# Query halves with four gaps instead of seven, and one wait for a group's four squares

## The chip, the cores and the metric

The kernel runs on one core of one Trainium2 chip. A core has TensorE (PE; its weight loads are shown apart as PEld), VectorE (DVE), ScalarE (ACT), GpSimd (POOL) and SyncE (SP). They run side by side and are ordered by semaphores: an instruction raises a counter when it is done, another waits for a value. The metric is the device time of one execution in microseconds, lower is better; the time before is 2617.41 us, the median of 3 runs (2613.95 to 2622.27).

## What is computed

One block of a graph network over 6250 nodes of 256 features: a sum over 100000 edges, an attention over all nodes whose softmax is replaced by its second-order expansion, a projection, and then a layer of 16 experts of which each node takes two. Cut to the part that matters:

```
xn = layernorm(x)
msgs = edge_weight[:, None] * xn[dst];  gnn = segment_sum(msgs, src)       # 100000 edges
q, k, v of 8 heads of 32;  qn, kn normalized
y = 0.5 * einsum('bhni,bhnj,bhije->bhne', qn, qn, kv_mod)                  # quadratic in q
  + scale**2 * einsum('bhnd,bhde->bhne', qn, kv) + scale**4 * vsum         # linear and constant
mix = (y[1:] / y[0]) @ Wproj.T + bproj                                     # numerator over denominator
x = x + gnn + mix;  x = x + experts(layernorm(x))
```

The quadratic term is computed as squares: a query is multiplied by fixed selections (sums of two of its elements), the results are squared, and the squares are multiplied by a table made from the keys and values.

## The kernel before

Four stages follow each other: the edges are sorted by node; the keys and values of 49 tiles of 128 nodes are summed up; the queries are answered; the experts run. The change touches the third stage, which the profile shows from about 1014 to 1827 us.

**The query stage.** The 49 tiles go in 13 batches of up to four (512 columns, the last batch has one tile). Each batch has two halves, c = 0 and 1, of four heads each: 26 halves, numbered z. I call an even and the odd half behind it a block; there are 12 blocks of full width. A half does on TensorE: turn_q (L1918, four transposes of the queries into PSUM, that ScalarE copies and squares in L955 and L956); four groups g of select and answer; one product R (L1967) from which VectorE makes dterm (L1500); one product den (L1974) from which VectorE makes rden (L1508) and then four reciprocals (L1514); and answer_rest (L1946, L1947), the linear part. select(z, g) (L1928) is four matmuls of 32 rows, one for each head, into four PSUM banks; ScalarE squares each bank (L969) into feat[g % 2]; answer(z, g) (L1939) is four matmuls with 32 output columns each, that add the squares' products into ps_Y. After the last answer VectorE makes oT (L1519), and when both halves of a batch have theirs, proj (L1823, two of them in a batch, each for two node tiles) multiplies by the projection weights.

**The edges.** Between these steps stand edge units, 440 in all, of which the key stage does the first 172 and each half of the query stage 11 (PER). A unit is two tiles of 128 edges. GpSimd gathers their rows of xn from HBM (L775, twice per unit, into 12 buffers, so six units ahead; it waits for the matmuls of the unit that used the buffer). ScalarE writes a square distance for a group q of four tiles (offsets, L915, four instructions), VectorE turns it into weights (L1361), four units ahead of their use. TensorE multiplies both tiles (L1811) into one of two PSUM buffers; VectorE adds the result to the node's rows (L1372; L1380 for a proj). PSUM buffer p % 2 is taken again only when the addition of unit p-2 is done (semaphore s_add). The DVE, ACT, PE and POOL programs each hold their own written order, and each engine executes it in that order: what stands behind a waiting instruction waits too. In VectorE's order the weights of a unit stand directly ahead of its addition, for every second unit.

**The order before.** gap_edges cuts the 11 units of a half into seven pieces (L102 to L109): 2, 2, 1, 2, 1, 2 and 1. pair_order (L112) gives each unit and each proj its place. Every one of the four matmuls of a select waits for the square that last read its bank, and every one of an answer for its own square; ScalarE waits for each select matmul by itself. The last answer of a half stands at the half's end, ahead of the first select of the next. The next half's transposes stand behind answer_rest, and ScalarE's order has one group of offsets ahead of its copy of them and one behind.

## Time and profile before

| | |
|---|---|
| median of 3 runs | 2617.41 us (2613.95 to 2622.27) |
| profiled execution, own time | 2606.09 us |
| its span | 2604.3 us |
| TensorE busy | 1992.8 us, 77% |
| VectorE busy | 1524.1 us, 59% |
| ScalarE busy | 1106.7 us, 42% |
| GpSimd busy | 1411.7 us, 54% |
| mean granted TensorE clock | 0.873 of full speed |

Busy shares are means over stages with different limits. What the change is worth must be read in the query stage. A matmul's end in the trace is modelled, and one 32-bit matmul of the program stands as two MATMUL rows. "issue" is waiting for which the profile shows no cause; "remote" or "another core or an unknown queue" is a wait whose releaser the profile could not name: on one core, a signal that came at no recorded instruction's end.

### The profile page before, as it was taken

Reading aid. Unit: us, or ns where it says so; the run is one execution under the profiler, and the core shown is the slowest. Engines: PE = TensorE matmul, PEld = TensorE weight load, DVE = VectorE, ACT = ScalarE, POOL = GpSimd, SP = SyncE. Lnnn points to the kernel's source line nnn. Section 1 sums busy time; section 2 is a strip of 40 time slices with the busy share of each in tenths; the row PEclk is TensorE's granted clock in tenths of the full one; section 3 lists DMA queues with packets and bytes.
Section 4 is the critical chain, followed back from the end, with each engine's and each line's share of the span. In section 5 each row is a group of like instructions: output and inputs, shape, how many; then the busy total and the mean of one; then the engine's idle time right before and its main releaser. Section 6 shows DMA issues by size and latency. Waiting matters only on the chain.

```text
span 2604.3 us, 43360 instructions
## 1 busy us (share of the span) xinstructions
PE 1992.8 (77%) x12034; PEld 1307.8 (50%) x12035; DVE 1524.1 (59%) x3810; ACT 1106.7 (42%) x3117; POOL 1411.7 (54%) x1315
## 2 busy tenths in 40 slices
PE   4656767699888887988888888888554799999940
PEld 3434543355545454444444444434443788888840
DVE  6988888788888885444443444444444334333338
ACT  3635552233333332444444444444442344444433
POOL 1263343577777774666666666665355355533333
PEclk9768878799999998999999889999555899999985
DMA  7300001233333232333333333359454455555564
GB/s 277 132 28 23 29 28 25 73 89 89 88 89 91 87 89 62 91 97 94 96 97 92 94 94 95 98 93 90 143 182 155 88 93 95 94 95 95 93 186 163
DMA packets 163353, 254.66 MB, mean 98 GB/s; under 512 B 27025, under 2 KB 123667, under 8 KB 163188
## 3 DMA queue, kind: packets, MB, share of 16 engines
q0 software_dynamic: 66864, 150.75, 25.0%
q1 hardware_dynamic: 93364, 99.37, 12.4%
q10 hardware_dynamic: 2960, 2.57, 0.3%
q8 instruction: 75, 1.23, 0.2%
q14 instruction: 90, 0.74, 0.1%
HBM read 188.61 MB, written 63.98 MB: 97 GB/s over the span
## 4 chain that ended last, share of the span: by engine, by line
PE 38%; another core or an unknown queue 7%; issue 6%; DVE 5%; ACT 3%; DMA 1%; SPq 1%; DVEq 0%; POOL 0%; ACTq 0%; POOLq 0%
PE bqk L2071 8%; PE bank L2051 8%; PE b L1811 8%; PE bank L1928 3%; PE bqk L1939 3%; PE b L1823 2%; PE bank L2011 1%; ACT big L915 1%; PE b L2041 1%; DVE big L1598 1%; ACT big L969 1%; PE b L2002 1%; PE bqk L1967 1%; DVE st L1136 1%
## 5 line engine op out<-in xcount | busy, mean ns | idle before, releaser
L775 POOL DMA_INDIRECT big<-xn_dram,big x880 | 904.6, 1028 | 461.2 <-issue 227.2
L1811 PE MATMUL b<-big 128*128 128x256 f32 x1760 | 502.2, 414 | 110.1 <-DVE acc L1372 57.5
L1811 PEld LDWEIGHTS b<-big 128*128 128x128 f32 x1760 | 330.4, 202 | 330.8 <-issue 144.0
L1372 DVE TENSOR_TENSOR acc<-acc,b 128x256 f32 x440 | 182.4, 415 | 263.1 <-PE b L1811 118.3
L804 POOL DMA_INDIRECT sum_dram<-mid,idxy x113 | 175.3, 1551 | 277.4 <-ACT mid L1043 207.5
L915 ACT ACTIVATE big<-big 128x128 f32<-128x128 f32 x880 | 279.0, 401 | 16.8 <-DVE big L1350 15.9
L2071 PE MATMUL bqk<-big,mid 128*128 x896 | 221.2, 390 | 28.4 <-issue 27.6
L1361 DVE SCALAR_TENSOR_TENSOR big<-big 128x512 f32<-128x512 f32 x220 | 151.5, 689 | 154.3 <-ACT big L915 144.8
L2051 PEld LDWEIGHTS bank<-late,mid 128*128 128x128 f32 x1808 | 221.5, 193 | 5.8
L969 ACT ACTIVATE big<-bank 128x512 f32<-128x512 f32 (+1 forms) x208 | 105.6, 576 | 279.2 <-PE bank L1928 168.7
L2051 PE MATMUL bank<-late,mid 128*128 128x128 f32 x1808 | 222.0, 276 | 0.0
L2071 PEld LDWEIGHTS bqk<-big,mid 128*128 128x128 f32 x896 | 161.0, 189 | 66.1 <-issue 47.7
L1687 DVE TENSOR_TENSOR mid<-bqk,mid 128x256 f32<-128x256 f32 x112 | 47.5, 425 | 239.2 <-PE bqk L2071 193.7
L1861 PE MATMUL bqk<-big,mid 128*128 128x512 f32 (+1 forms) x392 | 146.5, 517 | 13.3 <-ACT mid L919 13.2
L1038 ACT ACTIVATE late<-b 128x256 f32<-128x256 f32 x114 | 43.7, 383 | 264.8 <-PE b L2041 264.8
L784 POOL DMA_INDIRECT z_dram<-mid,idxz x98 | 97.7, 997 | 89.0 <-DVE idxz L1584 56.8
L1928 PE MATMUL bank<-big 32*128 32x512 f32 (+1 forms) x832 | 136.7, 675 | 3.4 <-issue 1.4
L1049 ACT ACTIVATE mid<-bank,b1c 128x128 f32<-128x128 f32 x452 | 128.8, 368 | 22.2 <-issue 13.9
L928 ACT ACTIVATE big<-bqk 128x256 f32<-128x256 f32 x49 | 18.8, 384 | 262.1 <-DVE big L1407 254.2
L1861 PEld LDWEIGHTS bqk<-big,mid 128*128 128x128 f32 x392 | 72.8, 196 | 108.9 <-issue 71.1
L1667 DVE COPY mid<-big 128x1024 f32 x115 | 87.8, 764 | 67.1 <-issue 61.1
L1390 DVE TENSOR_TENSOR big<-big 128x512 f32<-128x512 f32 x200 | 126.5, 684 | 0.0
(330 smaller groups left out, 3454.5 us busy)
## 6 DMA issues: line engine op xcount, KB each, us to landing
big<-w SPq DMA_DIRECT2D x32, 512.0 KB
mid<-z_dram SPq DMA_DIRECT2D x114, 130.0 KB, 2.1
mid<-b SPq DMA_DIRECT2D x113, 128.0 KB
big<-xn_dram,big POOLq DMA_INDIRECT x880
sum_dram<-mid SPq DMA_DIRECT2D x19, 640.0 KB, 13.8
big<-sum_dram SPq DMA_DIRECT2D x18, 640.0 KB, 8.6
acc<-x_pad SPq DMA_DIRECT2D x10, 640.0 KB, 6.5
xn_dram<-big SPq DMA_DIRECT2D x9, 640.0 KB, 3.2
```

The costliest lines, as they stand in the source:

```text
L775: pool.indirect_dma_start(out=gx[t % GB], out_offset=None, in_=xn_dram, in_offset=bass.IndirectOffsetOnAxis(ap=dstA[:, t:t + 1], axis=0)). ...
L804: pool.indirect_dma_start(out=sum_dram[t % 2], in_=yo[t % 4], in_offset=None, out_offset=bass.IndirectOffsetOnAxis(ap=idxy[t % 4][:, 0:1], ...
L915: act.activation(wd[t % (2 * EB)], iotaP, ACT.Square, scale=-1.0, bias=locA[:, t:t + 1]).then_inc(s_off, 1)
L969: act.activation(feat[g % 2][h][:, 0:n], bank[h][:, 0:n], ACT.Square).then_inc(s_feat, 1)
L1049: a = act.activation(hT[k % 2][:, c, :], ps_hT[k % 2][:, c * P:(c + 1) * P], ACT.Relu, bias=b1c[:, ds(ex * FC + c, 1)])
L1361: v.scalar_tensor_tensor(out=mine, in0=mine, scalar=0.0, in1=wA[:, 4 * q:4 * q + 4].unsqueeze(2).broadcast_to([P, 4, P]), op0=ALU.is_equal ...
L1372: v.tensor_tensor(mine, mine, ps_pair[p % 2][:, 0:C], ALU.add).then_inc(s_add, 1)
L1811: a = pe.matmul(ps_pair[p % 2][:, 0:C], wd[t % (2 * EB)], gx[t % GB], start=(j == 0), stop=(j == 1))
L1861: a = pe.matmul(bqk[:, lo:hi], xT[s % 2][:, c, :], wqkv[:, c, lo:hi], start=(c == 0), stop=(c == 1))
L1928: pe.matmul(bank[h][:, 0:n], sel[D * h:D * (h + 1), g, :], qT[z % 2][D * h:D * (h + 1), 0:n], start=True, stop=True).then_inc(s_sel, 1)
L2051: a = pe.matmul(ps_hT[k % 2][:, f * P:(f + 1) * P], w1c[k % 2][:, c, f * P:(f + 1) * P], zT[k % 2][:, c, :], start=(c == 0), stop=(c == 1))
L2071: a = pe.matmul(ps_y2[k % 2], hT[k % 2][:, c, :], w2s[:, ds(ex, 1), c, :].rearrange("p o f -> p (o f)"), start=(c == 0), stop=(c == FC - 1))
```

## The change

- A half has four gaps. The units of a gap are 2, 2, 3 and 4 in an even half, 3, 3, 2 and 3 in an odd one (CUTS). In a gap TensorE does select of group g+1, then answer of group g, then edge units; a proj stands behind the units of gaps 0 and 1. answer(z, 3) stands in the next half, behind its first select.
- One wait ahead of a select for all four squares of the group before, one ahead of an answer for its four squares, and on ScalarE one for the four select matmuls and one for the four answer matmuls that last read the buffers. The matmuls and squares raise their semaphores as before.
- turn_q of the next half stands directly behind answer(z, 1) and ahead of answer_rest; ScalarE copies it directly behind the squares of group 2.
- ScalarE's offsets of a gap stand behind the squares of the gap's group, the first of them one gap earlier.
- VectorE does dterm first in a half, ahead of the units of gap 0, and spreads the reciprocals over gaps 2 and 3.

Number and size of the matmuls, squares, additions, gathers and transfers are the same.

```diff
--- before.py
+++ after.py
@@ -99,14 +99,14 @@
     return KP + PER * z
 
 
-GAPS = 7
+CUTS = [(0, 2, 4, 7, 11), (0, 3, 6, 8, 11)]
 
 
 def gap_edges(z):
 
     first, n = first_edge(z), first_edge(z + 1) - first_edge(z)
-    cut = [first + -(-i * n // GAPS) for i in range(GAPS + 1)]
-    return [range(cut[i], cut[i + 1]) for i in range(GAPS)]
+    cut = [first + -(-c * n // CUTS[z % 2][-1]) for c in CUTS[z % 2]]
+    return [range(cut[i], cut[i + 1]) for i in range(4)]
 
 
 def pair_order():
@@ -114,9 +114,9 @@
     order = [("edge", e) for e in range(KP)]
     for z in range(2 * NQB):
         for i, gap in enumerate(gap_edges(z)):
+            order += [("edge", e) for e in gap]
             if i < 2 and z and z % 2 == 0:
                 order.append(("proj", QB * (z // 2 - 1) + 2 * i))
-            order += [("edge", e) for e in gap]
     order.append(("proj", NK - 1))
     return {what: i for i, what in enumerate(order)}
 
@@ -955,38 +955,35 @@
                 act.activation(qT[z % 2][:, 0:n], ps_X[:, 0:n], ACT.Copy)
                 act.activation(sqq[z % 2][:, 0:n], ps_X[:, 0:n], ACT.Square).then_inc(s_qTc, 1)
 
+            def asked(z, g):
+
+                if z == 2 * NQB:
+                    return []
+                return [e // 2 + 2 for e in gap_edges(z)[g] if e % 2 == 0]
+
             def query_half(z):
 
                 n = P * width(z // 2)
-                mine = [e // 2 + 2 for e in range(first_edge(z), first_edge(z + 1)) if e % 2 == 0]
 
                 def features(g):
+                    act.wait_ge(s_sel, 16 * z + 4 * g + 4)
+                    if 16 * z + 4 * g >= 8:
+                        act.wait_ge(s_ym, 16 * z + 4 * g - 4)
                     for h in range(4):
-                        m = 16 * z + 4 * g + h
-                        act.wait_ge(s_sel, m + 1)
-                        if m >= 8:
-                            act.wait_ge(s_ym, m - 7)
                         act.activation(feat[g % 2][h][:, 0:n], bank[h][:, 0:n], ACT.Square).then_inc(s_feat, 1)
 
-                def ahead(i):
-                    for q in mine[i:i + 1]:
+                for g in range(4):
+                    features(g)
+                    if g == 2 and z < 2 * NQB - 1:
+                        turn_q(z + 1)
+                    for q in asked(z, g)[1:]:
                         offsets(q)
-
-                ahead(0)
-                features(0)
-                ahead(1)
-                features(1)
-                ahead(2)
-                features(2)
-                ahead(3)
-                if z < 2 * NQB - 1:
-                    turn_q(z + 1)
-                ahead(4)
-                features(3)
-                for i in range(5, len(mine)):
-                    ahead(i)
+                    for q in (asked(z, g + 1) if g < 3 else asked(z + 1, 0))[:1]:
+                        offsets(q)
 
             turn_q(0)
+            for q in asked(0, 0)[:1]:
+                offsets(q)
             for z in range(2 * NQB):
                 query_half(z)
 
@@ -1095,6 +1092,10 @@
 
                 n[0] += 1
                 ins.then_inc(s_dve, 1)
+                return base[0] + n[0]
+
+            def marked():
+
                 return base[0] + n[0]
 
             def need(k):
@@ -1494,26 +1495,30 @@
                     if a == 0 and b and j < width(b - 1):
                         collect_proj(QB * (b - 1) + j)
 
-                next_proj(0)
-                edges(0)
+                def inverse(j):
+                    if j < width(b):
+                        cols = slice(P * j, P * (j + 1))
+                        mark(v.reciprocal(rden[:, cols], rden[:, cols]))
+
                 v.wait_ge(s_R, z + 1)
                 v.scalar_tensor_tensor(out=dterm[:, 0:n], in0=ps_X[:, 0:n], scalar=gvec[a], in1=qT[a][:, 0:n],
                                        op0=ALU.add, op1=ALU.mult).then_inc(s_t, 1)
-                next_proj(2)
-                edges(1)
-                edges(2)
+                edges(0)
+                next_proj(0)
                 v.wait_ge(s_den, z + 1)
                 if z:
                     v.wait_ge(s_o, z)
                 v.tensor_scalar(rden[:, 0:n], ps_X[:, 0:n], SCALE ** 4 * N, None, ALU.add).then_inc(s_denr, 1)
+                edges(1)
+                next_proj(2)
+                v.wait_ge(s_denr, z + 1)
+                inverse(0)
+                edges(2)
+                inverse(1)
+                inverse(2)
                 edges(3)
-                v.wait_ge(s_denr, z + 1)
-                for j in range(QB):
-                    if j < width(b):
-                        cols = slice(P * j, P * (j + 1))
-                        at = mark(v.reciprocal(rden[:, cols], rden[:, cols]))
-                    if j:
-                        edges(3 + j)
+                inverse(3)
+                at = marked()
                 v.wait_ge(s_ym, 16 * (z + 1))
                 need(at)
                 v.scalar_tensor_tensor(out=oT[b % 2][a][:, 0:n], in0=ps_Y[:, 0:n], scalar=cvec[a], in1=rden[:, 0:n],
@@ -1921,10 +1926,9 @@
             def select(z, g):
 
                 n = P * width(z // 2)
+                if z or g:
+                    pe.wait_ge(s_feat, 16 * z + 4 * g)
                 for h in range(4):
-                    m = 16 * z + 4 * g + h
-                    if m >= 4:
-                        pe.wait_ge(s_feat, m - 3)
                     pe.matmul(bank[h][:, 0:n], sel[D * h:D * (h + 1), g, :], qT[z % 2][D * h:D * (h + 1), 0:n],
                               start=True, stop=True).then_inc(s_sel, 1)
 
@@ -1934,8 +1938,8 @@
                 n = P * width(b)
                 if g == 0 and z:
                     pe.wait_ge(s_o, z)
+                pe.wait_ge(s_feat, 16 * z + 4 * g + 4)
                 for h in range(4):
-                    pe.wait_ge(s_feat, 16 * z + 4 * g + h + 1)
                     pe.matmul(ps_Y[D * h:D * (h + 1), 0:n], m2T[c][:, g, D * h:D * (h + 1)], feat[g % 2][h][:, 0:n],
                                   start=(g == 0), stop=(g == 3), skip_group_check=True).then_inc(s_ym, 1)
 
@@ -1962,33 +1966,32 @@
 
                 pe.wait_ge(s_qTc, z + 1)
                 select(z, 0)
+                if z:
+                    answer(z - 1, 3)
+                pe.matmul(ps_X[:, 0:n], gram[c], qT[c][:, 0:n], start=True, stop=True).then_inc(s_R, 1)
+                edges(0)
                 next_proj(0)
-                edges(0)
-                pe.matmul(ps_X[:, 0:n], gram[c], qT[c][:, 0:n], start=True, stop=True).then_inc(s_R, 1)
                 select(z, 1)
-                next_proj(2)
-                edges(1)
                 answer(z, 0)
-                edges(2)
                 pe.wait_ge(s_t, z + 1)
                 pe.matmul(ps_X[:, 0:n], blk, dterm[:, 0:n], start=True, stop=True).then_inc(s_den, 1)
-                edges(3)
+                edges(1)
+                next_proj(2)
                 select(z, 2)
                 answer(z, 1)
-                edges(4)
-                answer_rest(z)
                 if z < 2 * NQB - 1:
                     turn_q(z + 1)
+                answer_rest(z)
+                edges(2)
                 select(z, 3)
-                edges(5)
                 answer(z, 2)
-                edges(6)
-                answer(z, 3)
+                edges(3)
 
             pe.wait_ge(s_mom, 1)
             turn_q(0)
             for z in range(2 * NQB):
                 query_half(z)
+            answer(2 * NQB - 1, 3)
             proj(NK - 1)
```

Three places show how the instructions move. In these rows `bank` is the four select banks, `bqk` at L1939/L1943 is ps_Y and elsewhere ps_X, `b` the two PSUM buffers of the units; two L1811 (L1816) rows make one unit, and its first names the waits.

TensorE, end of an odd half and start of the next even one, in the kernel before:

```order
L1939 MATMUL bqk<-mid,big 32x512 [waits s_feat] x4
L1928 MATMUL bank<-big 128x512 [waits s_feat,s_qTc]
L1928 MATMUL bank<-big 128x512 [waits s_feat] x3
L1823 MATMUL b<-big 128x256 [waits s_add,s_o]
L1823 MATMUL b<-big 128x256 x3
L1811 MATMUL b<-big 128x256 [waits s_gath4,s_d,s_add]
L1811 MATMUL b<-big 128x256
L1811 MATMUL b<-big 128x256 [waits s_gath5,s_add]
L1811 MATMUL b<-big 128x256
L1967 MATMUL bqk<-big 128x512
```

and the same place in the changed kernel:

```order
L1932 MATMUL bank<-big 128x512 [waits s_feat,s_qTc]
L1932 MATMUL bank<-big 128x512 x3
L1943 MATMUL bqk<-mid,big 32x512 [waits s_feat]
L1943 MATMUL bqk<-mid,big 32x512 x3
L1971 MATMUL bqk<-big 128x512
L1816 MATMUL b<-big 128x256 [waits s_gath4,s_d,s_add]
L1816 MATMUL b<-big 128x256
L1816 MATMUL b<-big 128x256 [waits s_gath5,s_add]
L1816 MATMUL b<-big 128x256
L1828 MATMUL b<-big 128x256 [waits s_add,s_o]
L1828 MATMUL b<-big 128x256 x3
```

The half's last answer went from ahead of the next select to behind it; R and two units now stand between that answer and the proj that waits for oT (s_o).

TensorE, from answer_rest to the first unit whose buffer hangs on ScalarE's copy of the transposes, even half, before:

```order
L1946 MATMUL bqk<-big 128x512
L1947 MATMUL bqk<-big 128x512
L1918 MATMUL bqk<-ident,big 128x128 [waits s_denr]
L1918 MATMUL bqk<-ident,big 128x128 x3
L1928 MATMUL bank<-big 128x512 [waits s_feat] x4
L1811 MATMUL b<-big 128x256 [waits s_gath0,s_d,s_add]
L1811 MATMUL b<-big 128x256
L1811 MATMUL b<-big 128x256 [waits s_gath1,s_add]
L1811 MATMUL b<-big 128x256
L1939 MATMUL bqk<-big 32x512 [waits s_feat] x4
L1811 MATMUL b<-big 128x256 [waits s_gath2,s_d,s_add]
L1811 MATMUL b<-big 128x256
```

and after (an answer and the gap's first unit stand ahead of the unit that hangs on it, behind these rows):

```order
L1923 MATMUL bqk<-ident,big 128x128 [waits s_denr]
L1923 MATMUL bqk<-ident,big 128x128 x3
L1950 MATMUL bqk<-big 128x512
L1951 MATMUL bqk<-big 128x512
L1816 MATMUL b<-big 128x256 [waits s_gath2,s_d,s_add]
L1816 MATMUL b<-big 128x256
L1816 MATMUL b<-big 128x256 [waits s_gath3,s_add]
L1816 MATMUL b<-big 128x256
L1816 MATMUL b<-big 128x256 [waits s_gath4,s_d,s_add]
L1816 MATMUL b<-big 128x256
L1932 MATMUL bank<-big 128x512 [waits s_feat]
L1932 MATMUL bank<-big 128x512 x3
```

The transposes moved ahead of answer_rest, and three units stand behind it instead of a select.

VectorE at the same half boundary as the first place, before (TENSOR_LOAD and ISA read the number of the node tile for the next addition):

```order
L1372 TENSOR_TENSOR acc<-acc,b 128x256
L1519 SCALAR_TENSOR_TENSOR mid<-bqk,big 128x512 [waits s_dve,s_ym]
L1380 TENSOR_TENSOR acc<-acc,b 128x256 [waits s_add,s_pair]
L1380 TENSOR_TENSOR acc<-acc,b 128x256 [waits s_add]
L1361 SCALAR_TENSOR_TENSOR big<-big 128x512 [waits s_off]
```

and after, at a boundary from an even to an odd half:

```order
L1373 TENSOR_TENSOR acc<-acc,b 128x256
L1501 RECIPROCAL big<-big 128x128
L1524 SCALAR_TENSOR_TENSOR mid<-bqk,big 128x512 [waits s_dve,s_ym]
L1504 SCALAR_TENSOR_TENSOR big<-bqk,big 128x512 [waits s_R]
L1369 TENSOR_LOAD late
```

oT (L1519, now L1524) is followed by dterm, and the half's first addition stands behind both.

## Rows read from the trace of the kernel before

**Rows 1.** The page's chain that ended last, by engine.

```profile
PE 38%; another core or an unknown queue 7%; issue 6%; DVE 5%; ACT 3%; DMA 1%; SPq 1%; DVEq 0%; POOL 0%; ACTq 0%; POOLq 0%
```

**Rows 2.** Windows of one block each: start:end, us, busy by engine (count), PEclk, DMA share, GB/s.

```profile
1410.00:1477.00 67.00, 54.83 (x251) 26.99 (x249) 27.17 (x49) 30.53 (x79) 43.21 (x44) 0.90 0.33 95
...
sum 813.20, PE 688.15 PEld 347.80 DVE 346.75 ACT 382.18 POOL 517.11; mean PE 52.93 PEld 26.75 DVE 26.67 ACT 29.40 POOL 39.78
```

**Rows 3.** Groups in the query stage, GpSimd: count | busy, mean ns | idle before, releasers.

```profile
L775 POOL DMA_INDIRECT big<-xn_dram,big x524 | 517.1, 987 | 293.7 <-issue 123.2 <-PE b L1811 100.6 <-remote 69.9
```

**Rows 4.** Timeline: start, us, instruction, [idle before <- releaser]; one gather, and the squares of a group.

```profile
1430.47 0.95 POOL L775 DMA_INDIRECT big<-xn_dram,big  x1 [0.30 <-issue]
...
1428.88 2.06 ACT L969 ACTIVATE big<-bank 128x512 f32<-128x512 f32 x4 [6.54 <-PE bank L1928]
```

**Rows 5.** Waits, 1010 to 1780 us: engine line <- releaser: us in total, times, longest.

```profile
DVE big L1361 <- ACT big L915: 140.0, 42, 5.6
...
ACT big L955 <- remote: 88.8, 15, 7.4
...
PE b L1811 <- DVE acc L1372: 55.0, 26, 5.6
```

**Rows 6.** Timeline of TensorE, an even half from its transposes on.

```profile
1432.48 0.60 PE L1918 MATMUL bqk<-ident,big 128*128 128x128 f32 x4
...
1436.44 1.07 PE L1939 MATMUL bqk<-big 128*32 128x512 f32 x8
1441.66 2.07 PE L1811 MATMUL b<-big 128*128 128x256 f32 x4 [4.16 <-DVE acc L1372]
1443.66 1.73 PE L1939 MATMUL bqk<-mid,big 128*32 128x512 f32 x8
```

**Rows 7.** Timeline of SyncE, ScalarE and VectorE at the same place.

```profile
1438.09 0.37 SPq L612 DMA_DIRECT2D big<-w  x1
1438.09 0.60 ACT L955 ACTIVATE big<-bqk 128x512 f32<-128x512 f32 x1 [6.00 <-remote]
...
1439.06 1.27 ACT L915 ACTIVATE big<-big 128x128 f32<-128x128 f32 x4
...
1440.37 0.69 DVE L1361 SCALAR_TENSOR_TENSOR big<-big 128x512 f32<-128x512 f32 x1 [4.19 <-ACT big L915]
...
1441.18 0.42 DVE L1372 TENSOR_TENSOR acc<-acc,b 128x256 f32 x1
```

**Rows 8.** Timeline of TensorE, split steps and units behind each other.

```profile
1427.72 1.14 PE L1928 MATMUL bank<-big 32*128 32x512 f32 x8
1428.79 1.07 PE L1939 MATMUL bqk<-mid,big 128*32 128x512 f32 x8
1429.79 1.14 PE L1811 MATMUL b<-big 128*128 128x256 f32 x4
1430.76 1.02 PE L1946 MATMUL bqk<-big 128*128 128x512 f32 x2
...
1446.39 2.00 PE L1811 MATMUL b<-big 128*128 128x256 f32 x8
1448.23 1.02 PE L1967 MATMUL bqk<-big 128*128 128x512 f32 x2
...
1450.25 2.00 PE L1811 MATMUL b<-big 128*128 128x256 f32 x8
1452.18 1.07 PE L1939 MATMUL bqk<-big 128*32 128x512 f32 x8
```

**Rows 9.** Timeline at the end of a half and where TensorE waited for oT.

```profile
1445.55 0.75 DVE L1519 SCALAR_TENSOR_TENSOR big<-bqk,big 128x512 f32<-128x512 f32 x1 [0.84 <-PE bqk L1939]
...
1449.85 0.74 DVE L1500 SCALAR_TENSOR_TENSOR big<-bqk,big 128x512 f32<-128x512 f32 x1
...
1478.95 3.59 PE L1823 MATMUL b<-big 128*128 128x256 f32 x8 [2.81 <-DVE big L1519]
```

**Rows 10.** Timeline of TensorE, a stop of another length.

```profile
1594.40 1.30 PE L1811 MATMUL b<-big 128*128 128x256 f32 x4 [2.25 <-issue]
```

## Prediction, made before the changed kernel was run

> **What bounds the kernel now.** I read the page's chain first [rows 1]: TensorE holds 38%, VectorE 5%, and 7% is a signal whose sender the profile could not name. The chain mixes stages, so I then cut the query stage into windows of one block [rows 2]. Their sum is 813.20 us; without the 16 us from 1811 to 1827, the batch of one tile, the twelve full blocks take 797.20 / 12 = 66.4 us each. In the block at 1410 TensorE is busy 54.83 of 67 us at a granted clock of 0.90, VectorE 27.17, ScalarE 30.53. So TensorE leads, but it stands still for 12 us of a block and runs for a while at the lower of its two clock levels. GpSimd issues 44 gathers in a block. One that waits for nothing takes 0.95 us behind 0.30 us of issue [rows 4], 1.25 together, and 44 of them 55.0 us: that is the floor that the gathers set, 11.4 us under the block of today, and GpSimd indeed still waits 100.6 us for units and 69.9 us for unnamed signals [rows 3].
>
> Who stops TensorE says the view of waits [rows 5]: the addition L1372 (55.0 us in 26 waits, the longest 5.6). VectorE in turn waits 140.0 us for ScalarE's offsets L915, and ScalarE 88.8 us in 15 waits in front of its copy of the transposes, L955, for a signal that is unnamed. The timeline shows that as one chain [rows 6, 7]. The transposes start at 1432.48 and are through by their record at 1433.08, yet ScalarE starts L955 only at 1438.09, after 6.00 us idle, and SyncE, which waits for the same semaphore, issues its transfer at the same 1438.09. So TensorE's signal was 5 us late for two engines alike, while TensorE's own records go on to 1437.51. What comes late then runs down the written orders: copy and square, offsets at 1439.06, weights L1361 at 1440.37, addition at 1441.18, and TensorE, whose two PSUM buffers are full, starts its unit at 1441.66 after 4.16 us idle. It runs 2.07 us where the same unit has 1.14 [rows 8], and the answer behind it 1.73 instead of 1.07. The reader is to see two things: the price of the late signal (4.16 us idle, and from 1441.66 to the answer's end at 1445.39 3.7 us at half clock, of which 1.8 are lost), and that a step hangs on it only because it is the next one in an order. I counted eleven such places, one in nearly every even half. What makes TensorE's signals late no row tells; I have to forecast with that unknown.
>
> **The change part by part.**
>
> *The transposes earlier, more units behind them.* Before, between the transposes and the unit that stopped stood select, two units and an answer: 1432.48 to 1437.51, 5.0 us. Now it is transposes 0.5, answer_rest 1.7, three units 2.7, select 1.07, answer 1.00 and one unit 0.97: 8.0 us (the starts in [rows 8] give 1.07, 1.00 and 0.97; a second unit behind the first adds 0.87, since two take 1448.23 - 1446.39 = 1.84). The chain from L955 to the addition is as long as before: copy and square 1.0, one group of offsets 1.3, weights 0.7, addition 0.4. So the unit meets the same late signal with 3.0 us more cover, and 4.16 us idle become 1.2. Eleven times 3.0 is 33 us. The half-clock spell of 1.8 us goes too if the shorter stop leaves the clock up. After a stop of 2.25 us a unit took 1.30 us, nearer to the record of 1.14 that a unit at full clock has than to 2.07 [rows 8, 10], so the spell could go whole (20 us). Bounds: nothing, if the late signal comes at a place as bare as this one, and 53 us, if it stays here and the clock stays up. I take 40: the 33, and a third of the 20, since the two other stops of a block still lower the clock.
>
> *Fewer excursions between full and split array.* A unit behind a select of 32 rows or an answer of 32 columns takes 0.97 us, one behind another unit 0.87, and two units with such a split step behind them take 1452.18 - 1450.25 = 1.93 instead of 1.84 [rows 8]: 0.1 us lost behind a split step and 0.1 ahead of it, while an answer directly behind a select costs nothing more. I take 0.2 us for each excursion. A half has six before and four now (each select is followed by an answer): 0.4 us times 25 halves, -10 us. Bounds 0 and -20. The Trainium skill, "TensorEngine Tiling (Array Packing)", Key Properties, says that changing the tiling mode drains the engine. By that the count of mode changes matters, 14 before and 12 now in a half, since select and answer split the array in different ways. In sum that would be -5 instead of -10; the rows show no extra time between a select and an answer that follow each other (1.07 us from one start to the next), so I stay with my count.
>
> *One wait for four squares.* The select waits for the last square instead of the first. ScalarE does the four in 2.06 us [rows 4], and between a select and the next stand at least an answer, R or den, and two units, 1.00 + 0.86 + 1.84 = 3.7 us on top of the select's own 1.07. They begin 1428.88 - 1427.72 = 1.16 us behind the select's start, so they are done after 3.2 us. Cover: those units. Cost 0; if it is gone (ScalarE held in offsets) at most the 2.06 us of a group. On ScalarE the single waits take out short instructions that the idle time hides: 0.
>
> *The last answer in the next half, dterm first.* VectorE now stands at oT until the next half's select and the last answer are done; nothing else can pass it: dterm, the weights and the first addition. From the end T of that answer: oT starts 0.16 later, as at 1445.55, and takes 0.75, dterm 0.74 [rows 9], weights 0.69, addition 0.42, handovers 0.2: T + 3.0. TensorE does R (0.86) and two units (1.84) in 2.7 us, then its buffers are full. Cost 0.3 us in each of 25 halves, +8. Bounds: 0, since the old order too had a stop here (2.81 us once, where proj waited for oT [rows 9], and R and two units now stand in between), and +15. The proj gains nothing when oT is late, because it needs the first addition's buffer, which comes 2 us behind oT.
>
> *Reciprocals, gathers, weights.* VectorE has 27 of 67 us to do: the four reciprocals lie in its idle time, 0. Units now come in lots of up to four; at 2.50 us of gathers for each unit and six units ahead, a lot of four and the next of three are covered by the buffers, as select, answer and R stand between: 0.
>
> Sum against the profiled execution's own 2606.09: -40 - 10 + 8 = -42, so 2564. The median of the runs lies 11.3 us above that execution; the predicted time is 2564 + 11 = 2575 us.
>
> **Rivals.**
>
> *The late signal is hidden nearly everywhere.* If more cover shortens all three long stops of a block, the gathers become the bound: at most 11.4 us times 12 = 137 us, 2480. For: GpSimd's 170 us of waits, and VectorE and ScalarE under half busy. Against: a late result of a unit holds VectorE's addition in any order, and two buffers cover only one more unit. Two thirds of it would be 91 us: 2526.
>
> *Late signals find another bare place.* The stop at the transposes goes, one of the same size comes elsewhere; what stays is -10 + 8. Time 2615. For: at 1478.95 and 1594.40 TensorE stood without the transposes having a part. Against: the eleven places are the same ones of the program.
>
> *Slower: VectorE held at oT.* If the late stretch falls on the last answer, oT waits 5 us, and TensorE has only R and two units. From T: addition done at T + 5 + 0.91 + 0.74 + 0.69 + 0.45 = T + 7.8, TensorE full at T + 2.7, a stop of 5.1 us. In the old order, from an even to an odd half, TensorE had a select, two units, R and another select (5.0 us), and no dterm ahead of the addition (T + 7.1): 2.1 us. That is 3.0 us more and 1.8 at half clock in each of 12 boundaries, +58 us, with the gain at the transposes gone: 2673 if always, 2645 if in half of the blocks. It decides as soon as the last answer's signal is more than about 2 us late. For: VectorE did wait for it, and TensorE for VectorE, at 1478.95. The Trainium skill, "TensorE: Matmul & The Clock Gate", Architectural detail, calls the queues of ScalarE and VectorE strictly first in, first out, so nothing behind oT would slip past it; the row of 1478.95 agrees.
>
> **Numbers.** Forecast 0.42, its own range 2555 to 2608; hidden nearly everywhere 0.18; another bare place 0.15; held at oT 0.25. What measurement can tell from no change is 0.3%, 7.9 us. Faster by more is 0.42 + 0.18 = 0.60, within it 0.15, slower 0.25. The range of 8 in 10 takes in half of the large gain and the milder half of the loss: 2520 to 2645.
>
> **What would show it.** In the profile after: waits of ScalarE at L955 well under 88.8 us and TensorE's waits for the addition under 55.0 us; blocks of 63 us instead of 66.4; the granted clock of a block above 0.90 to 0.92. Wrong in its first step if L955 still waits as long and TensorE stops as long behind it. The split steps: TensorE's busy time in a block 1 us lower at equal clock. The last answer: oT's waits longer than before, and TensorE's stops behind it 0.3 us; if they are 3 us or more, the slower rival holds. If GpSimd has next to no waits for units left and a block is near 56 us, it is the large gain.

## The result: 1.5% slower, and the profile after

| | before | after |
|---|---|---|
| median of the runs, side by side | 2615.70 us (10 runs) | 2655.42 us (9 runs) |
| ratio, 95% interval | | 1.0147 [1.0126, 1.0168] |
| profiled execution, own time | 2606.09 us | 2654.58 us |
| query stage in it | 813.2 us | 862.9 us |

The forecast was 2575 us, 1.6% faster. The time lies just over the upper end of the range (2645), and of the rivals "VectorE held at oT" comes nearest to what happened. The stage is 49.7 us longer and the profiled execution 48.5: the whole loss is in the query stage. Without the batch of one tile, taken at 16 us as before, a block takes (862.9 - 16) / 12 = 70.6 us; it was 66.4.

The windows of the changed kernel (start:end, us, busy of PE, PEld, DVE, ACT and POOL with counts, granted clock, DMA share, GB/s), the stage and one block:

```profile
1008.70:1871.60 862.90, 668.59 (x3210) 342.38 (x3210) 339.62 (x623) 388.42 (x990) 514.12 (x524) 0.89 0.36 88
1403.60:1475.12 71.52, 54.47 (x256) 27.93 (x257) 28.06 (x52) 32.00 (x81) 43.58 (x44) 0.86 0.31 89
```

Against [rows 2] no engine has much more to do: TensorE is busy 54.47 us where it was 54.83, and VectorE and ScalarE have 1 to 1.5 us more. TensorE stands still 17.0 us instead of 12.2, and the granted clock is 0.86 instead of 0.90. So what is to be found is a wait. It is to be read from the view of waits of the changed kernel, 1010 to 1800 us (engine, line <- releaser: us in total, times, longest):

```profile
ACT big L973 <- remote: 120.1, 20, 8.0
...
PE b L1816 <- DVE acc L1373: 98.9, 30, 8.7
...
PE b L1828 <- DVE acc L1373: 62.4, 11, 7.4
DVE big L1524 <- remote: 54.7, 10, 7.2
DVE mid L1524 <- remote: 54.6, 10, 7.2
...
ACT big L955 <- remote: 9.4, 8, 1.3
```

Read from below. The copy of the transposes (L955) waits 9.4 us where it waited 88.8 [rows 5]: that part of the change did its work. VectorE's waits for ScalarE's offsets, 140.0 us before [rows 5], are down to 2.0 us, and that alone made nothing faster. In their place VectorE waits 109.3 us in 20 waits at oT (L1524) for a signal whose sender is unnamed (13.2 us before), and TensorE waits 161 us for additions; before, its waits for VectorE, additions and oT together, were 73.1 us in the same window. The two stops of the block, in the timeline of VectorE and of TensorE (start, us, instruction, [idle before <- releaser]):

```profile
1465.39 0.42 DVE L1373 TENSOR_TENSOR acc<-acc,b 128x256 f32 x1 [1.83 <-remote]
1465.73 0.95 DVE L1501 RECIPROCAL big<-big 128x128 f32<-128x128 f32 x1
1473.12 0.75 DVE L1524 SCALAR_TENSOR_TENSOR big<-bqk,big 128x512 f32<-128x512 f32 x1 [6.44 <-remote]
1473.82 0.75 DVE L1504 SCALAR_TENSOR_TENSOR big<-bqk,big 128x512 f32<-128x512 f32 x1
1474.64 0.42 DVE L1373 TENSOR_TENSOR acc<-acc,b 128x256 f32 x1
...
1436.94 3.75 PE L1828 MATMUL b<-big,mid 128*128 128x256 f32 x8 [7.28 <-DVE acc L1373]
...
1446.32 1.97 PE L1828 MATMUL b<-big,mid 128*128 128x256 f32 x8
...
1462.46 1.07 PE L1943 MATMUL bqk<-mid,big 128*32 128x512 f32 x8
1463.46 1.13 PE L1971 MATMUL bqk<-big 128*128 128x512 f32 x2
1464.43 1.03 PE L1816 MATMUL b<-big 128*128 128x256 f32 x4
1465.87 1.13 PE L1816 MATMUL b<-big 128*128 128x256 f32 x4 [0.41 <-issue]
1475.12 2.07 PE L1816 MATMUL b<-big 128*128 128x256 f32 x4 [8.12 <-DVE acc L1373]
```

The last answer (L1943) ends by its record at 1463.53. VectorE is free at 1466.68 and starts oT at 1473.12, 9.6 us after that end. dterm stands behind it although its product R (L1971) was there at 1464.6 by its record, and the addition behind dterm. TensorE has done the two units that its two PSUM buffers allow at 1467.0 and stops for 8.12 us; then it runs the next unit in 2.07 us instead of 1.13. The proj at 1436.94 is the same picture at the other half boundary: 7.28 us idle, and 3.75 us for what takes 1.97 at full clock (1446.32). The two stops make 15.4 us of the block's 17.0.

GpSimd's timeline over the same stretch, with one row of ScalarE's (the squares, L973) put among them, shows when late signals come free:

```profile
1463.00 1.38 POOL L775 DMA_INDIRECT big<-xn_dram,big  x1 [0.30 <-issue]
1464.69 0.96 POOL L775 DMA_INDIRECT big<-xn_dram,big  x1 [0.30 <-issue]
...
1467.21 0.96 POOL L775 DMA_INDIRECT big<-xn_dram,big  x1 [0.30 <-issue]
1468.16 2.06 ACT L973 ACTIVATE big<-bank 128x512 f32<-128x512 f32 x4 [4.46 <-remote]
1468.47 0.96 POOL L775 DMA_INDIRECT big<-xn_dram,big  x1 [0.30 <-issue]
1469.73 0.96 POOL L775 DMA_INDIRECT big<-xn_dram,big  x1 [0.30 <-issue]
1470.99 0.96 POOL L775 DMA_INDIRECT big<-xn_dram,big  x1 [0.30 <-issue]
1474.12 0.95 POOL L775 DMA_INDIRECT big<-xn_dram,big  x1 [2.17 <-remote]
```

Gather follows gather until 1471.95; then GpSimd stops, and 1.2 us later VectorE has its signal. The oT of 1401.57 started 1.14 us after the end of a gather followed by 2.16 us of rest, that of 1434.46 1.85 us after one followed by 2.19 us. In the kernel before, L955 at 1438.09 [rows 7] started 0.4 us after the gather that ended at 1437.70, and the next came at 1439.94. These four late signals came free in a pause of GpSimd, as did 18 of the 20 at oT in all. But it is no rule: the squares of 1468.16, 5.6 us behind the end of their select (1462.53), were released while gathers followed each other, and of the 59 unnamed waits of VectorE and ScalarE over 3 us in this window 27 ended like that, outside of any rest of GpSimd over 1 us (15 of 43 in the kernel before).

The semaphores' own times in the trace, which the timeline doesn't print, say more. TensorE's signals reach the others singly while the gathers run: those of the select at 1465.30, 1466.69, 1468.10 and 1468.14, those of the last answer at 1469.52, 1470.25, 1471.67 and 1473.09, most of them 1.4 us apart. Behind the last of these the next three come within 0.9 us, and in the kernel before eleven came from 1438.07 to 1439.91, ten of them within 0.45 us. So the answer's signals stand behind those of the select that the change put ahead of it.

Theory G is therefore: **TensorE's signals come late, one after another, while GpSimd's gathers follow each other, and catch up when it rests.** What a late signal costs then depends on what stands behind it in the order of the waiting engine.

### The profile page after: what moved, and what is told of

It reads as the page before. It is cut to its first block, busy times and chain, and to the rows that moved or that the text cites. A ratio compares the mean times of both kernels' runs of the same rounds, so it can differ in the third digit from the quotient of the medians.

```text
span 2652.8 us, 43054 instructions
## 1 busy us (share of the span) xinstructions
PE 1973.6 (74%) x12034; PEld 1305.7 (49%) x12035; DVE 1516.6 (57%) x3810; ACT 1113.6 (42%) x3117; POOL 1403.3 (53%) x1315
## 4 chain that ended last, share of the span: by engine, by line
PE 39%; another core or an unknown queue 9%; DVE 6%; issue 5%; ACT 1%; DVEq 1%; DMA 1%; SPq 1%; POOL 0%; POOLq 0%; ACTq 0%
PE bqk L2074 8%; PE bank L2054 7%; PE b L1816 7%; PE bank L1932 4%; PE bqk L1943 3%; PE b L1828 2%; PE bank L2014 1%; PE bqk L1977 1%; DVE acc L1373 1%; PE b L2044 1%; DVEq L1369 1%; DVE big L1603 1%; PE bqk L1950 1%; DVE big L1501 1%
## 5 line engine op out<-in xcount | busy, mean ns | idle before, releaser
L775 POOL DMA_INDIRECT big<-xn_dram,big x880 | 888.6, 1010 | 529.5 <-issue 231.1
L1816 PE MATMUL b<-big 128*128 128x256 f32 x1760 | 483.5, 409 | 131.8 <-DVE acc L1373 108.8
L1816 PEld LDWEIGHTS b<-big 128*128 128x128 f32 x1760 | 334.1, 202 | 291.5 <-DVE acc L1373 161.7
L2074 PEld LDWEIGHTS bqk<-big,mid 128*128 128x128 f32 x896 | 161.1, 189 | 66.0 <-issue 48.1
L973 ACT ACTIVATE big<-bank 128x512 f32<-128x512 f32 (+1 forms) x208 | 102.3, 578 | 209.3 <-remote 135.2
L973 ACT ACTIVATE mid<-bank 128x512 f32<-128x512 f32 (+1 forms) x208 | 102.2, 577 | 170.5 <-PE bank L1932 123.5
L1866 PE MATMUL bqk<-big,mid 128*128 128x512 f32 (+1 forms) x392 | 144.9, 513 | 13.2 <-ACT mid L919 12.4
L784 POOL DMA_INDIRECT z_dram<-mid,idxz x98 | 98.6, 1006 | 88.8 <-DVE idxz L1589 58.3
L1046 ACT ACTIVATE mid<-bank,b1c 128x128 f32<-128x128 f32 x452 | 129.2, 368 | 22.1 <-issue 11.4
L1932 PE MATMUL bank<-big 32*128 32x512 f32 (+1 forms) x832 | 131.0, 704 | 3.2 <-ACT big L956 1.2
```

The source lines that it names most:

```text
L775: pool.indirect_dma_start(out=gx[t % GB], out_offset=None, in_=xn_dram, in_offset=bass.IndirectOffsetOnAxis(ap=dstA[:, t:t + 1], axis=0)). ...
L973: act.activation(feat[g % 2][h][:, 0:n], bank[h][:, 0:n], ACT.Square).then_inc(s_feat, 1)
L1046: a = act.activation(hT[k % 2][:, c, :], ps_hT[k % 2][:, c * P:(c + 1) * P], ACT.Relu, bias=b1c[:, ds(ex * FC + c, 1)])
L1816: a = pe.matmul(ps_pair[p % 2][:, 0:C], wd[t % (2 * EB)], gx[t % GB], start=(j == 0), stop=(j == 1))
L1866: a = pe.matmul(bqk[:, lo:hi], xT[s % 2][:, c, :], wqkv[:, c, lo:hi], start=(c == 0), stop=(c == 1))
L1932: pe.matmul(bank[h][:, 0:n], sel[D * h:D * (h + 1), g, :], qT[z % 2][D * h:D * (h + 1), 0:n], start=True, stop=True).then_inc(s_sel, 1)
```

## The experiments

Ratios are to the kernel before, run on the same chip in the same batch, with 95% intervals. The kernel before took 2645 to 2649 us in the batches below, and 2616 in the one above, so times of different batches are compared by their ratios only, and differences of some 10 us between the waits of two profiles prove little.

### Which part of the change costs

**The changed kernel, its last answer back at the half's end** (a1):

```diff
                 select(z, 0)
-                if z:
-                    answer(z - 1, 3)
...
                 edges(3)
+                answer(z, 3)
```

> The changed kernel with the last answer of a half back at the half's end, ahead of the next half's first select; all else as changed. Theory H (VectorE is held at oT because the last answer stands behind the next select and its signal comes late): oT's waits fall from 109 us (20 waits, profile after) to under 50, TensorE's waits for additions from 161 us to under 90, and 30 to 60 us come back: ratio to before 0.992 to 1.004. Rival S (TensorE's signals are late wherever TensorE issues without a pause, and the pause only moves): the waits at oT shrink but others grow, ratio 1.008 to 1.018.

Measured: 1.0033 [1.0004, 1.0063]. 1.1 of the 1.5% are given back, some 30 us, but 0.3% of loss stays, though the transposes are earlier in it too. The time is as theory H had it, the waits are not: VectorE still waits 73.6 us at oT for unnamed signals (under 50 expected), TensorE 140.5 us for additions (under 90 expected), and ScalarE's unnamed waits in its larger group of squares are 201.1 us (120.1 in the changed kernel). That the delays move to other places, as rival S has it, is in this profile too.

**The changed kernel, VectorE's oT behind dterm and the additions of the next half's first gap** (a2):

```diff
+                edges(0)
+                if z:
+                    finish(z - 1)        # wait for the last answer, then oT
...
-                v.wait_ge(s_ym, 16 * (z + 1))
-                need(at)
-                v.scalar_tensor_tensor(out=oT[b % 2][a][:, 0:n], ...).then_inc(s_o, 1)
+                ready.append(marked())
```

> The changed kernel with VectorE's oT moved behind dterm and the additions of the next half's gap 0; TensorE's order as changed. Theory H: VectorE frees both PSUM buffers before it waits for the last answer, so the stop of 8 us ahead of the half's second or third unit goes in the odd halves; in the even ones proj still waits for oT. Ratio to before 0.990 to 1.005. Rival S: the first addition waits for its own late signal, which comes behind the answer's in the same order, so nothing is gained: 1.010 to 1.020.

Measured: 1.0145 [1.0095, 1.0195], no better than the changed kernel, as rival S had it. Its waits, 1010 to 1800 us:

```profile
PE b L1826 <- DVE acc L1373: 101.3, 34, 8.2
DVE big L1515 <- remote: 97.0, 19, 7.2
...
PE b L1838 <- DVE big L1492: 26.3, 5, 7.2
...
PE b L1838 <- DVE mid L1492: 16.2, 3, 6.8
```

The additions are no longer behind oT, but they are behind dterm (L1515), and dterm now waits 97.0 us in 19 waits for the signal of its product R, which stands in TensorE's order right behind the answer. The proj (L1838) waits 42.5 us for oT (L1492) besides. Moving one waiting instruction put the next one in its place.

**The kernel before, with the last answer behind the next select and nothing else** (b1):

```diff
                 select(z, 0)
+                if z:
+                    answer(z - 1, 3)
                 next_proj(0)
...
                 edges(6)
-                answer(z, 3)
```

> The kernel before with one edit: the last answer of a half stands behind the next half's first select, as in the changed kernel; seven gaps, waits for each square, transposes and VectorE's order as before. Theory H: this edit carries the loss: oT waits grow from 30 us to 80 or more, ratio 1.010 to 1.025. Rival S: the edit by itself costs little, 0.998 to 1.006, because the loss comes from the long stretches of TensorE work without a pause.

Measured: 1.0148 [1.0098, 1.0197]. This edit alone makes as much loss as the whole change has, 39 us. Its waits, 1010 to 1800 us:

```profile
PE b L1811 <- DVE acc L1372: 65.0, 21, 5.8
...
DVE big L1519 <- remote: 32.7, 8, 5.3
...
PE b L1823 <- DVE mid L1519: 27.3, 5, 6.0
PE b L1823 <- DVE big L1519: 24.9, 5, 5.9
DVE mid L1519 <- remote: 22.6, 5, 5.5
```

In the kernel before, oT waited 13.2 us for unnamed signals; here it is 55.3, less than the 80 expected. And the loss takes a way of its own: in this order the proj (L1823) stands directly behind the moved answer, and TensorE waits 52.2 us for oT there, in 10 waits, where it waited 8.3 before; its waits for additions are next to unchanged (65.0 against 57.3). In the changed kernel R and two units stand in between, and TensorE stops for the additions instead. So b1 shows that an answer in that place costs, and a1 what it costs in the changed kernel's own order.

**The kernel before, with the transposes earlier and nothing else** (b2):

```diff
+                if z < 2 * NQB - 1:
+                    turn_q(z + 1)
                 edges(4)
                 answer_rest(z)
-                if z < 2 * NQB - 1:
-                    turn_q(z + 1)
```

ScalarE copies them directly behind the squares of group 2, as in the changed kernel.

> The kernel before with one edit: the next half's transposes stand directly behind answer 1, ahead of a unit and of answer_rest, and ScalarE copies them directly behind the squares of group 2. By the prediction's first term this alone gives 33 to 53 us: ratio 0.980 to 0.988, with L955's waits for unnamed signals down from 88.8 us to under 20. Rival S: L955's waits go, but the late signal shows at the next unit instead; ratio 0.995 to 1.003.

Measured: 0.9927 [0.9901, 0.9953], 19 us of 2645, between the two ranges expected. The edit moves the transposes ahead of one unit and answer_rest only, so their cover is not quite that of the changed kernel. Its waits:

```profile
ACT big L969 <- remote: 132.6, 35, 13.1
DVE acc L1372 <- remote: 106.2, 30, 6.1
...
PE b L1811 <- DVE acc L1372: 35.1, 22, 6.0
ACT big L955 <- remote: 15.2, 9, 5.6
```

L955 lost 74 us of waiting (88.8 in [rows 5]) and TensorE 22 (57.3 before in this window). Most of the late signals now meet other instructions: with its smaller group (45.6) ScalarE's squares have 178.2 us of unnamed waits (98.3 before), the additions 106.2 (87.8).

**The kernel before, with one wait for a group and nothing else** (b3):

```diff
+                if z or g:
+                    pe.wait_ge(s_feat, 16 * z + 4 * g)
                 for h in range(4):
-                    if m >= 4:
-                        pe.wait_ge(s_feat, m - 3)
```

with the like on the answers, and on ScalarE ahead of the squares.

> The kernel before with one edit: one wait for the four matmuls or squares of a group, on TensorE and ScalarE, in place of one for each; order, gaps and signals as before. The prediction put it at 0: ratio 0.997 to 1.003. Rival W (the single waits let select and answer of a group overlap ScalarE's squares one by one, and the change took that away): a select waits for the last square, 1.003 to 1.010.

Measured: 0.9955 [0.9936, 0.9974]. A gain of 12 us where the forecast had none.

**The same, and one signal for the four matmuls of a select, the four of an answer and the four squares** (c1):

```diff
                 for h in range(4):
-                    pe.matmul(bank[h][:, 0:n], ...).then_inc(s_sel, 1)
+                    a = pe.matmul(bank[h][:, 0:n], ...)
+                a.then_inc(s_sel, 1)
```

> As b3_one_wait, and each group also raises its semaphore once, behind its last matmul or square, not four times. Theory T (TensorE's signals are delivered one by one, about 1.42 us apart while gathers are issued without a pause, so the late time grows with the number of signals): a block has 64 fewer TensorE signals, waits for unnamed signals fall by half or more, ratio 0.93 to 0.98. Rival D (the delay comes from somewhere else and is as long for one signal as for four): 0.997 to 1.004.

Measured: 0.9925 [0.9899, 0.9950]. The interval overlaps that of b3 (0.9955), and L955 still waits 88.7 us for unnamed signals: so signals stay late with 48 fewer of TensorE's select and answer signals in a block (the expectation miscounts them as 64), and theory T's large gain is refuted.

### What makes the signals late

**Gathers replaced by SyncE's transfers of the same bytes**, 128 consecutive rows each, in the changed kernel and in the kernel before (g1). The sums over edges are then not those of the edges; all else is computed.

```diff
-                pool.indirect_dma_start(out=gx[t % GB], out_offset=None, in_=xn_dram,
-                                        in_offset=bass.IndirectOffsetOnAxis(ap=dstA[:, t:t + 1], axis=0)
-                                        ).then_inc(s_gath[t // 2 % (GB // 2)], 16)
+                sp.dma_start(gx[t % GB], xn_dram[P * (t % NK):P * (t % NK + 1), :]
+                             ).then_inc(s_gath[t // 2 % (GB // 2)], 16)
```

> The changed kernel with the gathers of the edge units replaced by plain transfers of as many bytes: SyncE issues 128 rows of xn that lie one behind the other, to the same buffers under the same waits; GpSimd does nothing in this stage. The rows are not those of the edges, so the sums over edges are left out in this sense. Theory G (GpSimd's issue of indirect transfers is what holds TensorE's signals): the waits for unnamed signals at oT and at ScalarE's squares nearly vanish and a block takes 50 to 58 us instead of 71.5. Rival M (moving 32 KB-row transfers into SBUF holds them, whoever issues): signals stay late, blocks within 5 us of 71.5. Rival A (TensorE's array itself is slower than its records say): as M, late signals stay.

> The same replacement in the kernel before. Theory G: L955's 6 us waits vanish, a block takes 50 to 58 us instead of 66.4, and the two kernels come within 1% of each other. Rivals M and A: 6 us waits stay, and the changed kernel stays 1 to 2% slower than this one.

Measured: changed kernel 0.9011 [0.8987, 0.9035], 2383.8 us; kernel before 0.9065 [0.9035, 0.9094], 2398.1 us. One block each from a transpose to the next but one, first that of the changed kernel with direct transfers:

```profile
1287.14:1336.53 49.39, 49.19 (x261) 25.98 (x257) 27.93 (x51) 31.80 (x81) 0.00 (x0) 1.00 0.43 129
```

and that of the kernel before with them:

```profile
1296.71:1347.07 50.36, 49.99 (x258) 26.27 (x257) 28.13 (x52) 31.14 (x80) 0.00 (x0) 1.00 0.43 127
```

TensorE is busy for all but 0.20 and 0.37 us of a block at the full granted clock, and from 1010 to 1600 us no wait is for an unnamed signal. More bytes are moved at a time than with the gathers (129 GB/s against 89 in the block above), so the amount of traffic is not what delays signals, and TensorE is not slow by itself. The sign of the change seems to turn too: with prompt signals it is 0.6% faster than the kernel before (2383.8 / 2398.1, two runs each, intervals that touch), and its block is 0.97 us shorter. 0.80 us of that is less busy time of TensorE with as many matmuls at the same clock. The replacement also takes away the floor of 55 us a block that the gathers set, so not all of the 9 to 10% is the price of late signals.

**The moved last answer, without gathers** (g2): b1 with the same replacement.

> The kernel before with the last answer behind the next half's select (1.0148 with GpSimd's gathers), and the gathers replaced by SyncE's transfers of 128 consecutive rows, so that the sums over edges are not those of the edges. The same replacement gave 0.9065 in the kernel before. If the moved answer costs only because TensorE's signals come late while GpSimd gathers (theory G): 0.9065 to 0.909. If the order costs by itself, VectorE standing at oT in each of 25 halves whatever the signals: 0.9065 + 0.0148, 0.921.

Measured: 0.9096 [0.9065, 0.9128], 0.3% above the kernel before with direct transfers, with intervals that overlap; the same edit cost 1.48% beside the gathers. The order alone costs 0.3% or nothing. What VectorE waits for at oT in this kernel, 1010 to 1600 us:

```profile
DVE big L1524 <- PE bqk L1944: 15.8, 12, 1.6
DVE mid L1524 <- PE bqk L1944: 14.6, 11, 1.6
```

These are waits for the answer itself, 1.3 us on the average, and none is for an unnamed signal.

**Every second unit gathered by GpSimd, the others moved by SyncE, in the changed kernel** (h1). For half of the units the sums over edges are not those of the edges.

```diff
             for t in range(2 * EP):
+                if t // 2 % 2:
+                    continue
                 if t >= GB:
```

> The changed kernel with GpSimd's gathers for every second unit only; the other units' two transfers come from SyncE as 128 consecutive rows, so the sums over edges are not those of the edges. All transfers direct gave 0.9011. GpSimd then has 22 gathers of 1.25 us in a block, 27.5 us of some 51, and stops for a unit after each pair once the buffers are full. If it is gathers that follow each other without a stop that hold TensorE's signals back: signals late for 1 us at most, TensorE's waits for the addition under 30 us, 0.90 to 0.92. If each gather holds back a signal that meets it, whatever stands between: half of the loss stays, 0.95 to 0.97.

Measured: 0.9093 [0.9055, 0.9131], as expected for rows of gathers without a stop; of the 11.4 points between the changed kernel (1.0147) and all transfers direct (0.9011), half of them bring 10.5. GpSimd's timeline, its group from 1010 to 1600 us (count | busy, mean ns | idle before, releasers), and the window:

```profile
1300.98 0.95 POOL L790 DMA_INDIRECT big<-xn_dram,big  x1 [0.30 <-issue]
1304.92 0.95 POOL L790 DMA_INDIRECT big<-xn_dram,big  x1 [2.98 <-PE b L1831]
1306.18 0.95 POOL L790 DMA_INDIRECT big<-xn_dram,big  x1 [0.30 <-issue]
1308.92 0.95 POOL L790 DMA_INDIRECT big<-xn_dram,big  x1 [1.79 <-PE b L1831]
...
L790 POOL DMA_INDIRECT big<-xn_dram,big x258 | 261.7, 1014 | 347.1 <-PE b L1831 296.6 <-issue 50.5
...
1010.00:1600.00 590.00, 582.31 (x2993) 304.64 (x2996) 324.86 (x596) 378.69 (x948) 261.65 (x258) 0.99 0.43 124
```

Two gathers, then a rest of 1.8 to 3.0 us: VectorE has one unnamed wait at oT left (2.4 us), and TensorE is busy for 582 of 590 us. A gather takes its 0.95 us as before. So it is not the single gather that holds a signal up for long; the unbroken row of them does, or their sheer number. The floor that the gathers set is halved with them (22 gathers of 1.25 us, 27.5 us a block), so this gain is not the price of late signals alone either.

### Putting the good parts together, and the part that is left

**The kernel before with the transposes earlier and one wait** (d0: the edits of b2 and b3).

> The kernel before with the two parts of the change that made it faster alone: the transposes of the next half ahead of the units of gap 4 (0.9927 alone) and one wait for the four squares of a group (0.9955 alone). Seven gaps, VectorE's order and the last answer at home stay. If the parts add up: 0.988. If both only uncover the same late signals: 0.992. Against the changed kernel with its last answer back home (1.0033): a ratio of 0.988 here means that what is left of the change, four gaps with the units in lots of two to four and VectorE's dterm ahead of the additions, costs 1.5% by itself; 1.00 here would mean that the two gains don't stand together.

Measured: 0.9895 [0.9857, 0.9933]. If the parts add up it is 0.9882, but the interval also takes in the 0.9927 of the earlier transposes alone, so that they add up is likely and not shown. It has the lowest ratio of the kernels that do all of the work, with intervals that overlap those of b2, c1, d1 and k3: 1.0% under the kernel before and, by the two ratios, 2.5% under the changed one.

**The same, with one signal for a group** (d1: the edits of c1 besides).

> The same, and one signal for the four matmuls of a select, the four of an answer and the four squares (alone with one wait: 0.9925). If fewer signals of TensorE mean fewer late ones: 0.985. If the signal count has no part beside the earlier transposes: as without it, 0.988.

Measured: 0.9925 [0.9893, 0.9957]. Fewer signals bring nothing here.

a1 (1.0033) has both parts of d0 and is 1.4% behind it. What else it holds is the four gaps, dterm's place and answers close behind selects.

**a1, with VectorE's dterm behind the additions of the first gap** (k1):

```diff
+                edges(0)
                 v.wait_ge(s_R, z + 1)
                 v.scalar_tensor_tensor(out=dterm[:, 0:n], ...).then_inc(s_t, 1)
-                edges(0)
```

> The changed kernel with its last answer back home (1.0033) and VectorE's dterm behind the additions of the half's first gap again. Against the kernel before with the transposes earlier and one wait (0.9895), a1 keeps three things: four gaps with lots of two to four units, dterm ahead of the additions, each answer close behind a select. If dterm's place is the cost (it waits for R, and the additions behind it with it): 0.99. If it is not: 1.003, as a1.

Measured: 1.0043 [1.0022, 1.0063]. dterm's place is not it.

**d0, with the units dealt out in the changed kernel's lots** (k2):

```diff
-GAPS = 7
+CUTS = [(0, 2, 2, 4, 4, 7, 7, 11), (0, 3, 3, 6, 6, 8, 8, 11)]
```

> The kernel before with the transposes earlier and one wait (0.9895), and with the units of a half dealt out in the changed kernel's lots (2, 2, 3, 4 and 3, 3, 2, 3) to gaps 0, 2, 4 and 6 of the seven, none in the others. So a select has no unit between itself and the answer of the group before, while the order of everything else stays. If the lots are what costs (gathers come in an even stream, units in lots, and a late signal meets a longer row of work behind it): 1.00. If the place of dterm or the moved answers cost: 0.99.

Measured: 0.9983 [0.9959, 1.0008], 0.9% above d0. The lots are some two thirds of the 1.4%, by ratios of two batches. The rest (0.9983 to 1.0033) is no larger than the two intervals are wide, and is left open. The profiles don't show where the 0.9% arises, since the profiled execution of k2 (2628 us) is as long as that of d0 (2629).

**d0, with GpSimd four units ahead instead of six** (k3), with real gathers:

```diff
-                    pool.wait_ge(s_pair, ORDER["edge", (t - GB) // 2] + 1)
+                    pool.wait_ge(s_pair, ORDER["edge", (t - GB) // 2 + 2] + 1)
```

> The same kernel of 0.9895, where GpSimd waits for the unit four back instead of six before it overwrites a buffer: it gathers for at most four units ahead, with real gathers. If TensorE's signals are held only as long as gathers follow each other without a stop (theory G), shorter runs of gathers free them sooner: fewer unnamed waits in the query stage, and 0.98 to 0.99 in spite of less work ahead. If the stops of GpSimd don't matter and only its lead does: more waits of TensorE for gathers, 0.995 to 1.01.

Measured: 0.9940 [0.9914, 0.9966], between the two ranges expected. GpSimd's group from 1010 to 1800 us tells why, first in d0:

```profile
L775 POOL DMA_INDIRECT big<-xn_dram,big x503 | 495.4, 985 | 297.0 <-issue 123.5 <-PE b L1810 91.8 <-remote 81.7
```

and in k3:

```profile
L775 POOL DMA_INDIRECT big<-xn_dram,big x507 | 499.3, 985 | 301.2 <-issue 131.5 <-PE b L1810 98.1 <-remote 71.7
```

It rests as long as before (170 us against 174): with 44 gathers of 1.25 us in a block of 66, the length of its rests is set by the work that is left, not by its lead. The edit did not change what it was to change, so the run decides nothing about theory G. (The unnamed waits of VectorE and ScalarE over 1 us did fall, from 342 to 262 us, and the kernel was no faster for it.)

## Why the prediction was wrong, point by point

**The step that failed: "the last answer in the next half, dterm first", +8 us.** Taking it out of the changed kernel gives back 1.1%, some 30 us (a1); put into the kernel before, where the proj stands right behind it, it costs 1.48%, 39 us (b1). The working took the answer's end T and let oT start 0.16 us later, as in [rows 9], where the signal was prompt. The unknown, the late signal, stood in the text two paragraphs above, and was counted at the place where the trace showed it and nowhere else. But the change put a new instruction at the head of VectorE's order that waits for a signal of TensorE, in every half, with dterm, weights and the addition behind it. With T + 9.6 in place of T + 0.16, the sum of the prediction gives, without the weights, which here come behind it, an addition at T + 11.1 (1474.64, the row says), and TensorE without a buffer long before.

**The bound of +15 us was not a bound.** For a cost that is not in the trace both ends were to come from rows, however far. The row for the upper end was there: 6.00 us late at L955 [rows 7]. Twenty-five halves with such a delay, less the 2 us that two units cover, are an estimate of 100 us; with the eleven places that the trace of before shows, 44 us. The measured 30 to 39 lie near the latter.

**The rival "VectorE held at oT" was right in place, chain and sign.** It gave T + 7.8 for the addition and a stop of 5.1 us; the block has 8.12 and 7.28. It priced 58 us for the twelve even boundaries and took the gain at the transposes away; in fact both kinds of boundary stop, L955's waits went all the same, and the kernel lost 38 us by its ratio. Its condition, more than about 2 us late at the last answer, was met in most halves (20 waits, 5.5 us each). It had a chance of 0.25, and against it spoke nothing in the trace: the eleven late places before were where they were because there an instruction was waiting, not because TensorE was late only there. The rule of the Trainium skill cited there ("TensorE: Matmul & The Clock Gate", Architectural detail: VectorE's queue is first in, first out) agrees with the trace as far as it goes: dterm, with its product recorded at 1464.6, started at 1473.82 behind oT; but R's own signal came at 1473.80, so the row can't tell which of the two held it. The row of 1478.95, named there as agreeing, shows TensorE behind oT and nothing of VectorE's order.

**The transposes: right in kind, half the size.** 40 us forecast in a range of 0 to 53, 19 us measured (b2). The check named for it held (L955's waits from 88.8 to 15.2 us). Two things were not in the sum: the cover of 3.0 us was counted whole at each of eleven places, while TensorE's waits for L1372 shrank by 22 us only; and the late signals moved on to the squares and additions, as the rival that had them find another bare place said.

**Four gaps: the -10 us for fewer split steps was right, the 0 for the lots was not.** Where both kernels run at the full clock without late signals (g1), TensorE's busy time in a block is 0.80 us lower in the changed kernel, 0.4 us in a half, as forecast. The count of mode changes that goes with the Trainium skill's rule ("TensorEngine Tiling (Array Packing)", Key Properties: a change of tiling mode drains the engine) gave half of it, -5 us; the trace agrees with the count of excursions, though the new place of the transposes is in the 0.80 too. Beside the gathers it is not to be seen: there the lots cost 0.9% (k2 against d0), 23 us. "Lots of up to four are covered by the buffers" was the second step that failed: it looked at gathers alone. By which way the lots cost stays open. That a select and an answer without a unit between them leave the squares waiting for late signals would be a guess from the order, and the two profiles do not bear it out: ScalarE's unnamed waits at the squares are 177.7 us in k2 and 179.6 in d0. TensorE's waits for the squares fell (8.5 against 22.6 us) and those for VectorE grew (94.6 against 71.9), in executions of the same length.

**One wait for four squares, 0: it gained 0.45%.** The cover that the working named did not hold everywhere: TensorE waited 20.4 us for the last squares ahead of its selects (b3), where it had waited 0.8. ScalarE's unnamed waits at L955 were shorter (58.1 against 88.8 us). Why the sum is a gain the runs do not tell; fewer signals beside them (c1, d1) brought nothing that could be told apart.

**The sum.** From the kernel before to the changed one lead four steps, each between two kernels that were run: transposes and one wait -1.05% (before to d0), the lots +0.9 (d0 to k2), the rest of the new order +0.5, left open (k2 to a1), and the moved answer +1.1 (a1 to the changed kernel). Each comes from ratios of different batches, with intervals of 0.2 to 0.4% on either side.

**Is theory G shown?** Shown is that the unnamed waits, the half-clock spells and the price of the moved answer go when GpSimd gathers nothing (g1, g2), that they all but go as well when it gathers half as much and rests after each pair (h1), and that neither TensorE's load nor the bytes moved bring them. Fewer signals (c1) did not take them away. Not shown is that a rest of GpSimd is what frees a signal, since some four in ten of the long waits ended without one. Nor is the mechanism: the direct transfers read consecutive rows, the gathers scattered ones, and the runs do not part GpSimd's issuing from that for the gathers that were taken away. For the issuing speaks h1, whose remaining gathers are scattered too.

## What to carry to other kernels

Where the trace shows a signal arriving late for a reason that it can't name, the delay belongs to no place: ask of every instruction that the change puts at the head of an in-order engine what its producer's signal would cost at that delay, and take the delay times the places as the upper bound. While GpSimd issues indirect transfers one behind the other, give each result of TensorE that an engine waits for several microseconds of other work behind it, and keep what the next unit needs ahead of the instruction that waits; but expect the delay to turn up at the next waiting instruction, as in a2 and b2. And split a change of many parts before it is judged: here two parts gained 1.0% together, and the moved answer and the lots lost more; and one saving, that of the split steps, showed only where the signals were prompt.

## What the runs showed of the hardware

Signals of TensorE reached ScalarE and SyncE 5.0 us (1438.09) and VectorE 9.6 us (1473.12) after the producing matmul's recorded end while GpSimd issued indirect transfers 1.25 us apart. They then came singly, often 1.4 us apart, and in bursts of 0.04 to 0.06 us in some of GpSimd's rests (ten within 0.45 us at 1439.5). With the transfers issued by SyncE, or half of them so and GpSimd resting 1.8 to 3.0 us after each pair, the longest wait at oT was 1.6 us (g2) and 2.4 us (h1), and from 1010 to 1600 us the granted clock was 1.00 and 0.99 against 0.88 in the changed kernel, with TensorE busy 588 and 582 of 590 us against 458. By the ratios the changed kernel took 0.901 and 0.909 of the kernel before instead of 1.015. At full clock a block with four excursions to the split array fewer took 0.80 us less of TensorE's time.
